# Layer 3's routing: one-hot rows by comparison over all tiles, three of four row products moved behind the slots

## The edit

The 16 MAX8, the 16 FIND_INDEX8 with their value loads, the conversion of the indices and the comparison with the numbers 0 to 7 are replaced by five operations over all tiles at once: a reduction to the row maxima, a comparison of the logits with them, a product with the weights 8, 7, ..., 1 (so that of equal maxima the first counts), a reduction to the largest product, and a comparison of the weights with it. Of the four products of the rows with their scores, each over four tiles, the last three now stand behind the computation of the slots and ahead of the map of tiles to experts. The score's sigmoid reads the reduced maxima.

```diff
@@ layer3_ffn, ScalarE
-            nc.scalar.activation(score, te(mx)[:, :, 0], ACT.Sigmoid).then_inc(scored, 1)
+            nc.scalar.activation(score, top, ACT.Sigmoid).then_inc(scored, 1)
@@ layer3_ffn, VectorE
             own(V.tensor_copy(lg, ps[4][:, 0:NT * E3]))
-            for t in range(NT):
-                i = V.max(out=mx[:, t * 8:(t + 1) * 8], in_=lg[:, t * 8:(t + 1) * 8])
-            i.then_inc(scored, 1)
+            V.tensor_reduce(top, te(lg), axis=k.X, op=ALU.max).then_inc(scored, 1)
             dve.wait_ge(scored, 1)
-            for t in range(NT):
-                i = V.max_index(out=idx[:, t * 8:(t + 1) * 8], in_max=mx[:, t * 8:(t + 1) * 8], in_values=lg[:, t * 8:(t + 1) * 8])
-            own(i)
-            own(V.tensor_copy(idxf, idx.rearrange("p (t e) -> p t e", t=NT)[:, :, 0]))
-            V.tensor_tensor(te(onehot), col["iota8"][:, None, :].broadcast_to([P, NT, E3]), idxf[:, :, None].broadcast_to([P, NT, E3]),
-                            ALU.is_equal).then_inc(top_done, 1)
+            first = col["first8"][:, None, :].broadcast_to([P, NT, E3])
+            own(V.tensor_tensor(te(hit), te(lg), top[:, :, None].broadcast_to([P, NT, E3]), ALU.is_equal))
+            own(V.tensor_tensor(te(hit), te(hit), first, ALU.mult))
+            own(V.tensor_reduce(chosen, te(hit), axis=k.X, op=ALU.max))
+            V.tensor_tensor(te(onehot), first, chosen[:, :, None].broadcast_to([P, NT, E3]), ALU.is_equal).then_inc(top_done, 1)
             V.tensor_copy(xs[:, :, D], col["token"])
             dve.wait_ge(scored, 2)
-            for q in range(NQ):
+
+            def scaled(q):
                 a, b = q * TQ, (q + 1) * TQ
                 V.tensor_tensor(xs[:, a:b, 0:D], k.h[:, a:b, :], score[:, a:b, None].broadcast_to([P, TQ, D]), ALU.mult).then_inc(xs_done, 1)
 
+            scaled(0)
             dve.wait_ge(rank_bank, 1)
...
             V.tensor_copy(slot, slotf).then_inc(slot_done, 1)
+            for q in range(1, NQ):
+                scaled(q)
@@ laid_out
-        "router3": a["L3_ffn_router_w"].T, "iota8": rows(np.arange(E3, dtype=f)),
+        "router3": a["L3_ffn_router_w"].T, "first8": rows(E3 - np.arange(E3, dtype=f)),
```

More of the change, by code:

```diff
@@ L80 @@
     "p6": [("wq3", D), ("wk3", D), ("wv3", D), ("wp3", D), ("bq3", 1), ("bk3", 1), ("bv3", D), ("bp3", D)],
-    "p7": [("router3", E3), ("iota8", E3), ("before", P), ("tile_starts", NT), ("iota23", R3), ("token", NT), ("spare", R3)],
+    "p7": [("router3", E3), ("first8", E3), ("before", P), ("tile_starts", NT), ("iota23", R3), ("token", NT), ("spare", R3)],
     "ga3": [("gate3", E3 * F3)],
@@ L2337, in room @@
         return small[:, at[0] - n:at[0]]
-    mx, lg, onehot, tot, cum, place, pos = (room(NT * E3) for _ in range(7))
-    idx, slot, expert_col = room(NT * 8).bitcast(k.u32), room(NT).bitcast(k.u32), room(R3).bitcast(k.u32)
-    idxf, score, slotf, mapf, place_f = room(NT), room(NT), room(NT), room(R3), room(R3)
+    hit, lg, onehot, tot, cum, place, pos = (room(NT * E3) for _ in range(7))
+    slot, expert_col = room(NT).bitcast(k.u32), room(R3).bitcast(k.u32)
+    top, chosen, score, slotf, mapf, place_f = room(NT), room(NT), room(NT), room(NT), room(R3), room(R3)
     y_row = room(R3).bitcast(k.u32)
```

## The program it belongs to

```python
logits = jnp.einsum('td,ed->te', x, router_w)
top_logit = jnp.max(logits, axis=-1)
top_idx = jnp.argmax(logits, axis=-1)
score = jax.nn.sigmoid(top_logit)
onehot = jax.nn.one_hot(top_idx, n_experts, dtype=x.dtype)
xs = x * score[:, None]
g = jnp.einsum('td,edf->etf', xs, expert_gate)
u = jnp.einsum('td,edf->etf', xs, expert_up)
h = jax.nn.silu(g) * u
eo = jnp.einsum('etf,efd->etd', h, expert_down)
moe_out = jnp.einsum('te,etd->td', onehot, eo)
sh = jax.nn.silu(x @ shared_gate) * (x @ shared_up) @ shared_down
return (moe_out + sh).reshape(seq, bs, d)
```

## Baseline

| | us |
|---|---|
| median of 3 runs | 808.33 (805.28 to 808.94) |
| profiled execution: its time | 807.55 |
| profiled execution: its span | 805.6 |
| last norm of layer 3 starts | 694.29 |
| logits copied by VectorE | 711.13 |
| first scatter on GpSimd starts | 722.96 |
| last scatter on GpSimd starts | 742.23 |
| first fetch is issued | 744.51 |
| last part of the fetch lands | 752.14 |
| last return on GpSimd starts | 799.83 |

### Profiler output for the unedited kernel

How to read it: one execution, slowest core, us unless ns; L and a number is a source line. 1 busy time by engine, 2 the same in 40 slices (tenths; PEclk the granted TensorE clock), 3 DMA queues, 4 the chain that set the end, 5 groups by cost and what they waited for, 6 DMA issues and landing times. The chain is left out here.

```text
span 805.6 us, 10669 instructions
## 1 busy us (share of the span) xinstructions
PE 628.4 (78%) x3362; PEld 470.2 (58%) x3362; DVE 522.8 (65%) x1391; ACT 377.0 (47%) x686; POOL 338.5 (42%) x426
## 2 busy tenths in 40 slices
PE   6847969999999968799974998879716516469894
PEld 5646648888888846567753445857503315344683
DVE  6475726666666655769867877457989876663353
ACT  4555335555555535255533466635658542322231
POOL 5777015666666644000484632333120050206286
PEclk9866989999999997689986898569957768569798
DMA  9100058444444419400000003000000000001533
GB/s 344 49 2 0 1 107 140 128 129 129 125 129 129 129 31 281 175 1 1 1 1 0 1 0 53 1 1 1 2 0 0 1 0 2 1 4 49 138 35 32
DMA packets 33560, 47.46 MB, mean 59 GB/s; under 512 B 7840, under 2 KB 19104, under 8 KB 32480
## 3 DMA queue, kind: packets, MB, share of 16 engines
q1 hardware_dynamic: 29680, 44.20, 20.3%
q0 software_dynamic: 3824, 2.57, 2.5%
HBM read 41.49 MB, written 5.26 MB: 58 GB/s over the span
## 5 line engine op out<-in xcount | busy, mean ns | idle before, releaser
L512 POOL TENSOR_TENSOR act_lo<-w_dn,act_hi 128x512 fp32r<-128x512 f32 x88 | 114.0, 1296 | 99.4 <-ACT act_hi L578 99.4
L734 DVE TENSOR_TENSOR work<-bank,w_ga 128x512 f32<-128x512 f32 x88 | 60.9, 692 | 75.7 <-PE bank L342 63.4
L578 ACT CAST act_hi<-w_dn 128x512 fp32r<-128x512 f32 x88 | 54.6, 621 | 89.9 <-DVE w_dn L743 89.9
L743 DVE TENSOR_TENSOR w_dn<-bank,work 128x512 f32<-128x512 f32 x88 | 59.7, 680 | 0.0
L247 POOL TENSOR_SCALAR shift<-mv 128x8 f32<-128x8 f32 x12 | 3.5, 293 | 131.9 <-DVE mv L230 131.3
L261 ACT ACTIVATE h<-x,shift,rstd 128x128 f32<-128x128 f32 x72 | 29.5, 483 | 49.6 <-POOL shift L252 49.6
L585 ACT ACTIVATE bank<-bank 128x512 f32<-128x512 f32 x88 | 51.0, 580 | 3.5 <-PE bank L342 2.2
L1580 PE MATMUL bank<-w_p,arena 128*128 128x512 f32 x96 | 44.3, 612 | 1.7 <-ACT arena L1502 1.7
L2379 POOL DMA_INDIRECT out_dram<-arena x23 | 35.9, 1562 | 22.3 <-DVE arena L2468 17.1
L1065 PEld LDWEIGHTS bank<-arena,work 128*128 128x128 f32 x256 | 32.5, 198 | 20.8 <-ACT work L1042 20.2
L340 PE MATMUL bank<-hT_hi,hi_gate 128*128 128x512 f32 x88 | 36.1, 410 | 6.2 <-DVE w_dn L743 5.5
(11 more groups left out here) (443 smaller groups left out, 1755.9 us busy)
## 6 DMA issues: line engine op xcount, KB each, us to landing
w_ga<-combine SPq DMA_DIRECT2D x32, 256.0 KB, 3.3
w_ga<-combine SPq DMA_DIRECT2D x16, 224.0 KB, 3.2
w_ga<-combine SPq DMA_DIRECT2D x16, 192.0 KB, 3.1
w_ga<-combine SPq DMA_DIRECT2D x16, 160.0 KB, 2.8
w_ga<-combine SPq DMA_DIRECT2D x16, 128.0 KB, 3.0
w_ga<-combine SPq DMA_DIRECT2D x16, 96.0 KB, 2.9
w_p<-p_dram SPq DMA_DIRECT2D x1, 1536.0 KB, 8.2
sorted_x<-zero SPq DMA_DIRECT2D x1, 1483.5 KB, 21.7
```

What stands on the lines that cost most here:

```text
L512: G.tensor_tensor(act_lo[:, i % 3, :], act3[:, i % 3, :], act_hi[:, i % 3, :], ALU.subtract).then_inc(lo_done, 1)
L578: nc.scalar.copy(act_hi[:, i % 3, :], act3[:, i % 3, :]).then_inc(hi_done, 1)
L734: V.tensor_tensor(prod[:, i % 4, :], ups[i % 3][:, :], wb[:, i % NB, :], ALU.mult).then_inc(prod_done, 1)
L743: V.tensor_tensor(act3[:, i % 3, :], gates[i % 3][:, :], prod[:, i % 4, :], ALU.mult).then_inc(act_done, 1)
```

## Expected

One chain without slack bounds the kernel: VectorE's routing, sixteen scatters, the fetch, the expert loop's 23 returns. Slots 3.5 us earlier plus 0.6 us for the clock make 4.1 us off, giving 804.2 us, range 801.8 to 806.6.

## Measured

The kernel needs nearly the same time, 0.37% less.

The changed kernel takes 803.75 us (median of 12 runs, 802.36 to 805.03) against 806.93 us of the kernel before, timed beside it (12 runs, 805.28 to 809.94). The ratio is 0.9963, with a 95% interval of 0.9952 to 0.9973: 3.0 us less, between 2.2 and 3.9. The profiled execution took 802.64 us with a span of 800.8 us. That span is 4.8 us shorter than before, but VectorE copies the logits at 709.51 instead of 711.13, so 1.6 us of the difference arose in layers that nobody touched.

What follows compares the result with a forecast made beforehand.

Steps and rivals of the forecast that it cites:

- Small operations replaced by few: Routing on VectorE: four operations over 128 elements, about 1.3 us, replace 32 small steps; the one-hot starts 2.45 us earlier.
- The products out of the way of the ranks: VectorE before the slots: with one product instead of four, PE's ranks release the slot arithmetic, 3.5 us earlier.
- The later work of VectorE: Behind the slots: three late products (1.9 us) delay expert map and shared expert, which still start some 1.6 us earlier.
- the warning: First shared product: PE waits about 1 us longer, 19.4 us of shared work at half speed, end near 820 us; thought unlikely.
- the clock at the expert loop: Before the fetched rows: PE's idle shrinks from 3.83 to about 2 us; kept clock saves up to 2 us, one chance in three.

## Looking back

### Why the prediction was right, and which term was off

**The main cause.** The kernel became 3.0 us faster (ratio 0.9963, 0.9952 to 0.9973) because the slots are ready 3.5 us earlier after the logits, 7.24 instead of 10.76 us, and everything behind them hangs on them in one chain: sixteen scatters issued back to back, the fetch, the first expert tiles, 23 returns issued back to back. In the trace the first scatter starts 3.51 us earlier, the last 3.38, the first fetch is issued 3.28 earlier, and the first and last returns come 2.97 and 3.00 earlier. It is shown in the traces by taking the parts singly. With the reductions alone (all four row products still ahead of the slots) the slots came 2.44 us earlier and the first return 2.66 and, in a second profile, 2.87; the time fell by 0.37% and, measured again, by 0.28%. With the move of three products alone (the old maxima and searches kept) the slots came 1.08 us earlier and the first return 0.93. At the slots the parts add up to the whole (2.44 + 1.08 = 3.52 us). In the measured times they don't: the parts took 0.28% to 0.37% and 0.30% off, both together 0.37%, and each figure is known to 0.1% to 0.2%.

**The forecast's number.** The forecast of 804.2 us was 4.1 us taken off a median of 808.33 us from 3 runs. The kernel before, timed in 12 runs, has 806.93. So the base was 1.4 us too high and the gain about 1 us too large, and that 804.2 lies so near the measured 803.75 is in part luck. A gain of over 0.5% was given a chance of 0.50 and one within 0.5% a chance of 0.46; the less likely of the two, 0.37%, came.

**Small operations replaced by few.** The prediction gave each operation over 128 elements 0.28 to 0.29 us and a step of 0.03 to 0.04 to the next, and had the one-hot comparison 2.45 us earlier. It came 2.45 us earlier (1.62 instead of 4.07 us after the logits). The old form ran 16 maxima in 1.19 us and 16 index searches with their loads in 2.28, each on 8 elements per partition; four operations over all tiles took 1.29 us.

**The products out of the way of the ranks.** The prediction had PE's ranks, and no longer the four products, release the slot arithmetic, 3.5 us earlier in all. The copy of the counts now waits 0.63 us for PE and starts 3.53 us earlier, as forecast.

**The later work of VectorE.** The prediction had the expert map and the shared expert still start 1.6 us earlier than before, in spite of the late products. The first shared product came 1.77 us earlier. It also warned of the other side: a longer wait of PE for that product might lower its clock for the whole shared expert and end the kernel near 820 us. The wait grew from 1.79 to 2.95 us, and in the first profile the clock stayed up; in a second profile of the same kernel, after a wait of 1.94 us, it fell for 3.4 us, and the shared matmuls ended 1.7 us later, still ahead of the fetched rows. Three more products on VectorE that nobody reads made the wait 5.29 us; the clock was then low over some 6 us of matmuls, and the shared matmuls ended 5.1 us later. Of these, 2.2 are the later start and 3.0 the low clock, where the warning let all 19.4 us of shared work run at half speed. So the warning named a real effect but priced it several times too high. The slack of the shared expert covers the 1.7 us but not the 5.1: there PE took up the expert loop 3.5 us later and the first return came 1.1 us later than in the first profile of the changed kernel. In the measured times (ratios 0.9968 and 0.9963, each known to 0.0010 to 0.0015) such a loss can't be told.

**The term that was off: the clock at the expert loop.** The prediction put 0.6 us in the sum, one chance in three of 2 us, for a clock that stays up when PE's idle before the fetched rows shrinks to about 2 us. In the profiled execution the idle shrank from 3.83 only to 2.56 us, as PE's shared work ended 1.8 us earlier but the first rows came 3.0 and not 3.5 us earlier. The clock fell all the same, 2.1 us after PE's last matmul. The stretch from VectorE's passing the fetch to the first return took 6.53 us, against 6.49 before: nothing gained. A gain at this place does occur, 1.1 us of the 2 that were allowed for, but in single executions, and it doesn't need the shorter idle: in a second profile of the same kernel the clock fell too, but was up again in time, the stretch took 5.34 us, and the first return came at 43.13 instead of 44.66 us. The kernel with the reductions alone showed 6.32 and 5.35 us in two profiles, with idles of 3.72 and 3.82 us, no shorter than before. In these four profiles the stretch was short where the clock was up again within 0.8 us of VectorE's passing the fetch, whatever the idle. The Trainium skill (TensorE: Matmul & The Clock Gate, "What's actually happening") says that the gate's monitor isn't restarted with a kernel, so that one kernel measures different numbers of slow matmuls from run to run; the two profiles of the changed kernel agree, with 6.53 and 5.34 us for the same stretch.

**What was left out.** The prediction moved scatters, fetch and first return by the full 3.5 us. 0.16 us went at the first scatter, which took 1.42 us instead of 1.26 with the late products running beside it, and 0.1 us between the last scatter and the fetch. In the first profile another 0.3 us went in the fetch itself (from its first issue to VectorE's passing it 8.03 us against 7.76), but the second profile shows 7.80, so that part varies between executions. 3.5 us less these 0.2 to 0.3 is 3.2 to 3.3, within the measured 2.2 to 3.9; the forecast of 4.1 lay 1.1 above the measured 3.0, of which the clock term is 0.6 and these losses 0.2 to 0.3; the rest is within the interval.

**What stays open.** How much of the 3.0 us the move of the products gives can't be told from the times: the kernel without it had the same ratio in one comparison (0.9963 each) and was 0.09% slower in the other, well within either interval. The trace shows its 1.08 us at the slots and 0.8 to 0.9 at the issue of the fetch. With the move alone the time fell by 0.30% (0.15% to 0.45%), which is 1.2 to 3.6 us and more than the 0.7 to 0.9 us that its trace accounts for; no run explains the rest. What decides in which executions the clock falls isn't shown either. Single profiles differ by 4.5 us (708.56 to 713.03) at the copy of the logits, in layers that are the same in all kernels, so such remainders can't be read from spans.

### To carry to other kernels

Where an engine steps through tiles with an instruction for each, and each has few elements, ask whether one strided or broadcast operation over all tiles does it, even if it takes more passes: five passes here replaced 16 maxima, 16 index searches, a conversion and a comparison, and took 1.6 instead of 4.0 us. Then look at what stands in program order between a producer on another engine and the consumer of its answer; work that nobody waits for yet goes behind it, so long as its own readers keep slack. Compare stages from a common instruction near the change, and take a second profile before a difference behind a DMA or a change of clock is given a cause.

### What the runs showed of the hardware

An indirect DMA takes GpSimd longer to issue while VectorE multiplies two operands from SBUF. In the kernel before and with the reductions alone, which have no such product beside the scatters, the first scatter took 1.26 us and the others 0.95 to 0.97. With the three late products behind the slots the first took 1.42 to 1.43, with three more products the second took 1.34 too, and with six more also the third and fourth took longer, 1.14 and 1.15:

```profile
721.33 1.43 POOL L2374 DMA_INDIRECT sorted_x<-arena  x1 [17.19 <-DVE arena L2429]
723.06 1.34 POOL L2374 DMA_INDIRECT sorted_x<-arena  x1 [0.30 <-issue]
724.70 1.14 POOL L2374 DMA_INDIRECT sorted_x<-arena  x1 [0.30 <-issue]
726.14 1.15 POOL L2374 DMA_INDIRECT sorted_x<-arena  x1 [0.30 <-issue]
727.60 0.96 POOL L2374 DMA_INDIRECT sorted_x<-arena  x1 [0.30 <-issue]
```

(timeline of GpSimd with six more products). The shared expert's products, which read one operand from PSUM, left the scatters beside them at 0.96. The Trainium skill (GPSIMD Engine Reference, "1. Specifications") says that GpSimd shares its SBUF interfaces with VectorE and contends with VectorE instructions that have two SBUF inputs; the traces agree, with 0.16 to 0.37 us for an issue.

TensorE's granted clock, as a share of full speed, moved between 1.0 and 0.5 at different places in executions of the same kernel. At the wait for the first shared product, after an idle of 2.95 us it stayed at 1.0 in one profile of the changed kernel, and after one of 1.94 us it fell during the next matmuls in the other. In the kernels with three and six more products, after 5.29 us and after 6.30 us, it was at 0.5 both times. Ahead of the expert loop the idle was 0.89 us in three profiles: with six more products the clock then stayed at 1.0, and in the other two it fell 1.5 us (the changed kernel's second profile) and 2.5 us (three more products) after PE had taken up work again. So the length of the last idle doesn't tell by itself whether the clock falls; what does was not tested.
